# Four stages of an attention and feed-forward program: preparation moved into a running stage, attention side work rescheduled, expert weights loaded earlier

### What is the reference?

```python
x = x + _L0_xattn_ref(ctx, ctx, _layernorm(x), ssm_kernel, D, 8)      # long convolution
x = x + _L0_ffn_ref(_layernorm(x), norm_w, w_gv, w_out)               # quantised feed-forward
x = x + _L1_xattn_ref(_layernorm(x), ctx, ctx, Wq, bq, Wk, bk, Wv, bv, Wo, bo)
x = x + _L1_ffn_ref(_layernorm(x), w_gate, w_shared_up, w_shared_down, w_up, w_down)

def _L1_xattn_ref(query, key, value, ...):       # (16, 256, 512): 16 heads of 16 over 256 features
    q, k, v = heads(query^T Wq^T + bq), heads(key^T Wk^T + bk), heads(value^T Wv^T + bv)
    attn = softmax(q k^T / 16)                   # 512 x 512 for each head
    return (merge(attn v) Wo^T + bo)^T

def _L1_ffn_ref(x, ...):                         # 4096 tokens, 64 experts, 6 of them for each token
    s = sigmoid(x w_gate); choose top 6; weights w = s / sum(s)
    routed = sum over the chosen e of w_e * (silu(g) * v) w_down[e],  (g, v) = x w_up[e]
    return shared(x) + routed
```

### What was edited?

Three groups of edits. `attention_weights` is removed: `bit_ffn` now loads the attention weights and biases, takes each tile's statistics on VectorE two tiles later, turns the weights on TensorE ahead of the last tile's hidden part and copies them on ScalarE; WT and the biases are held for the whole program, and earlier stages use WT as scratch. In attention the output addition (w), the sums (p) and the moments (e) are placed in three steps, the projections and the second value product one step later, the first half of the last sums ahead of the turning of the maxima, and the first batch's pieces are ordered so that the first half of the heads is stored and loaded before the second. In `route` the weights of every fourth expert are loaded to buffers of their own, and `experts` loads the others to three rotating ones.

```diff
     def tile_stats(self, dve, n, count, group=1):
+        self.tile_sums(dve, n, group)
+        self.tile_moments(dve, n, count, group)
+    def tile_sums(self, dve, n, group=1):
         v = self.nc.vector
         v.memset(self.hold[:, :], 0.0)
         for s in range(group):
             i = v.bn_stats(self.stats[:, s, :], at(self.X, n + s))
         i.then_inc(self.tiles, 1)
+    def tile_moments(self, dve, n, count, group=1):
+        v = self.nc.vector
         dve.wait_ge(self.tiles, self.STEPS * count + 1)
         v.memset(self.hold[:, :], 0.0)
         for s in range(group):
...
+            for i, n in enumerate(("Wq", "Wk", "Wv", "Wo")):
+                sp.dma_start(raw[:, i, :, :], a["L1_xattn_" + n].rearrange("(t p) f -> p t f", p=P)).then_inc(raw_in, 16)
+            for t, n in ((bq, "bq"), (bk, "bk"), (bo, "bo"), (bv, "bv")):
+                for j in range(CT):
+                    sp.dma_start(t[:, j:j + 1], a["L1_xattn_" + n][j * P:(j + 1) * P].rearrange("(p a) -> p a", a=1)).then_inc(b_in, 16)
...
+            def stats(n):
+                dve.wait_ge(S["x_done"], n + 2)
+                norm.tile_stats(dve, n, n)
...
                 product(n, s, 1)
                 maximum(n, s, 1)
+                if type(n) is not int or n >= 2:
+                    stats(n - 2)
                 product(n, s, 2)
...
             back(NT - 2, 0)
+            stats(NT - 2)
             back(NT - 1, 1)
+            stats(NT - 1)
+            norm.finish_vector(dve)
+            dve.wait_ge(pb_done, 1)
+            nc.vector.tensor_tensor(bo[:, :], bo[:, :], pb, ALU.add).then_inc(bo_done, 1)
+            dve.wait_ge(bo_done, 1)
...
+            for i in range(4):
+                act.wait_ge(turn_done, i + 1)
+                nc.scalar.copy(WT[:, i, :, :], pw[i]).then_inc(turned, 1)
             h_out(NT - 1, 1)
+            norm.finish_scalar(act)
...
+            pe.wait_ge(raw_in, 64)
+            for i in range(4):
+                pe.wait_ge(S["vg_free"], 2 + 4 * NT - 1 + i % 2)
+                for k in range(CT):
+                    for o in range(CT):
+                        ins = nc.tensor.transpose(pw[i][:, k, o * P:(o + 1) * P], raw[:, i, o, k * P:(k + 1) * P], ident[:, :])
+                ins.then_inc(turn_done, 1)
             h_in(NT - 1, 1)
             for half in range(2):
                 down(NT - 1, 1, half)
+            pe.wait_ge(turned, 4)
+            pe.wait_ge(b_in, 16 * 4 * CT)
+            for o in range(CT):
+                for k in range(CT):
+                    ins = nc.tensor.matmul(pb[:, o:o + 1], WT[:, 3, k, o * P:(o + 1) * P], bv[:, k:k + 1], start=(k == 0), stop=(k == CT - 1))
+            ins.then_inc(pb_done, 1)
...
-def attention_weights(nc, a, norm, ident, WqT, WkT, WvT, WoT, bq, bk, bo):
...
-            norm.all_tiles(dve)
-            norm.finish_vector(dve)
-            for i, t in enumerate((WqT, WkT, WvT, WoT)):
-                dve.wait_ge(t_done, i + 1)
-                nc.vector.tensor_copy(t[:, :, :], pt[i][:, :, :]).then_inc(t_out, 1)
...
-    PIECES = ("q0", "Q0", "q1", "Q1", "k0", "K0", "k1", "K1")
+    PIECES = ("q0", "Q0", "k0", "K0", "q1", "Q1", "k1", "K1")
-    SIDE = {0: ("l0", "v0"), 1: ("o0", "a0"), 2: ("v1", "g3", "n0"), 3: ("a1",), 4: ("q0", "d0"), 5: ("Q0",), 7: ("q1",), 8: ("Q1", "t0"),
-            9: ("s0",), 10: ("k0",), 11: ("K0",), 12: ("u0",), 13: ("k1", "g0"), 14: ("K1",), 18: ("r0",), 20: ("y0",), 21: ("w0", "g1"),
-            23: ("y1",), 24: ("w1",), 29: ("g2",)}
+    SIDE = {0: ("l0", "v0"), 1: ("o0", "a0"), 2: ("g3", "n0"), 3: ("v1",), 4: ("a1", "d0"), 5: ("q0",), 6: ("Q0",), 8: ("q1",),
+            9: ("Q1", "t0"), 10: ("s0",), 11: ("k0",), 12: ("K0",), 13: ("u0",), 14: ("k1", "g0"), 15: ("K1",), 18: ("r0",), 20: ("y0",),
+            21: ("w0", "g1"), 22: ("p0",), 23: ("y1", "e0"), 24: ("w1",), 25: ("p1",), 26: ("e1",), 29: ("g2",)}
...
+    def paired(b):
+        return type(b) is int and b == 0
+    def place(b, kind, j):
+        key = int(kind in "kK")
+        return 2 * j + key if paired(b) else 2 * key + j
...
-            for i in range(4):
-                store(0, i, i + 1, 16 * (i + 1))
-            load(0, 0)
-            load(0, 1)
+            for half in range(2):
+                for i in (2 * half, 2 * half + 1):
+                    store(0, i, i + 1, 16 * (i + 1), paired=True)
...
-                    wait(dve, S["qk_mm"], 4 * b - 2)
+                    wait(dve, S["qk_mm"], 3 if type(b) is int and b == 1 else 4 * b - 2)
...
                     nc.vector.scalar_tensor_tensor(x, pmisc[:, :], bo[:, j:j + 1], x, ALU.add, ALU.add).then_inc(S["x_done"], 1)
+                elif kind == "p":
                     dve.wait_ge(S["x_done"], CT * b + j + 1)
-                    norm.tile_stats(dve, CT * b + j, CT * b + j)
+                    norm.tile_sums(dve, CT * b + j)
+                elif kind == "e":
+                    norm.tile_moments(dve, CT * b + j, CT * b + j)
...
-                    av(b, s, U - 1, 0)
                     av(b, s, U - 1, 1)
                     return
...
                 if h % 2 == 1 and u > 0:
                     av(b, s, u - 1, h // 2)
+                if n == STEPS - 1:
+                    av(b, s, u, 0)
...
+            for i in range(KEPT):
+                sp.dma_start(wu0[:, i, :, :], a["L1_ffn_w_up"][KEEP * i].rearrange("(k p) h -> p k h", p=P)).then_inc(S["kept"], 16)
+                sp.dma_start(wd0[:, i, :], a["L1_ffn_w_down"][KEEP * i]).then_inc(S["kept"], 16)
...
-                sp.dma_start(wu[:, s, :, :], wup[e].rearrange("(k p) h -> p k h", p=P)).then_inc(w_loaded[s], 16)
-                sp.dma_start(wd[:, s, :], wdown[e]).then_inc(w_loaded[s], 16)
+                if s > 0:
+                    sp.dma_start(wu[:, s - 1, :, :], wup[e].rearrange("(k p) h -> p k h", p=P)).then_inc(w_loaded[s - 1], 16)
+                    sp.dma_start(wd[:, s - 1, :], wdown[e]).then_inc(w_loaded[s - 1], 16)
```

More of the change, by code:

```diff
@@ L273, with ssm_attention @@
 WC = W1C + W2C
-def ssm_attention(nc, kpad, qT, cT, arena, gv, wo, tern, sums_out, scales):
+def ssm_attention(nc, kpad, qT, cT, arena, gv, wo, tern, sums_out, scales, scratch):
     NB4 = LT * B
@@ L284, in ssm_attention @@
         spill = st.sb("spill", [P, 2, B, WRAPPED])
-        wf, wqf = st.sb("wf", [P, 2, 4, L]), st.sb("wqf", [P, 4 * L])
-        wq, wide = wqf[:, :].bitcast(BF16).rearrange("p (s i d) -> p s i d", s=2, i=4), wqf[:, 0:WC * P]
+        wf, wqf = st.sb("wf", [P, 2, 4, L]), scratch[:, :, :, :].rearrange("p i k o -> p (i k o)")
+        wq, wide = wqf.bitcast(BF16).rearrange("p (s i d) -> p s i d", s=2, i=4), wqf[:, 0:WC * P]
         sums, tot, rs = st.sb("sums", [P, WC]), st.sb("tot", [P, 2]), st.sb("rs", [P, 2])
@@ L528, in _, with transpose_out @@
             add(H0 - 1, LT - 1)
-def transpose_out(nc, x, qT, X, ident, identb, tern, w1T, w2T, norm):
+def transpose_out(nc, x, qT, X, ident, identb, tern, w1T, w2T, scratch, norm):
     XS = 4
@@ L536, in transpose_out @@
         norm = norm(st)
-        xin, wq = st.sb("xin", [P, XS, CT, L]), st.sb("wq", [P, 2, 4, L], BF16)
+        xin = st.sb("xin", [P, XS, CT, L])
+        wq = scratch[:, :, :, :].rearrange("p i k o -> p (i k o)").bitcast(BF16).rearrange("p (s i d) -> p s i d", s=2, i=4)
         pt = [st.ps(f"pt{i}", [P, L]) for i in range(2 * CT)]
@@ L683, in next_id, with bit_ffn @@
     return next(_ids)
-def bit_ffn(nc, X, mean, rstd, residual, norm_w, w1T, s1, w2T, s2, identb, rows, side):
+def bit_ffn(nc, a, X, mean, rstd, residual, w1T, s1, w2T, s2, ident, identb, rows, side, WT, biases):
+    norm_w = a["L0_ffn_norm_w"]
+    bq, bk, bo = biases
     HT = F2 // P
@@ L707, in bit_ffn @@
         blank, blank_made, blanked = st.sb("blank", [P, ROW]), st.sem("blank_made"), st.sem("blanked")
+        raw, bv = st.sb("raw", [P, 4, CT, C]), st.sb("bv", [P, CT])
+        raw_in, b_in, turn_done, turned, pb_done, bo_done = (st.sem(n) for n in "raw_in b_in turn_done turned pb_done bo_done".split())
+        norm = Norm(nc, st, X, mean, rstd)
+        pw = [p[:, :].rearrange("p (k o) -> p k o", k=CT) for p in (*pg, *pv)]
+        pb = px[:, 0, 0:2 * CT].bitcast(F32)
         block = st.block()
@@ L729, in _ @@
             sp.wait_ge(blanked, 16 * 9)
+            sp.wait_ge(b_in, 16 * 4 * CT)
         @block.vector
@@ L1146, in context, with store @@
                 sp.dma_start(cx[:, :, :], ctx[bass.ds(b, 1), :, :].rearrange("a (t p) l -> p (a t) l", p=P)).then_inc(S["cx_loaded"], 16)
-            def store(s, i, ready, done):
-                w, t = i // 2, i % 2
+            def store(s, i, ready, done, paired=False):
+                t, w = (i // 2, i % 2) if paired else (i % 2, i // 2)
                 sp.wait_ge(S["split"], ready)
-                sp.dma_start(scr[s, w, :, t * P:(t + 1) * P, :].rearrange("r p l -> p r l"), prt[:, t, :, :]).then_inc(S["stored"], 16)
```

(64 more changed lines are left out.)

2 lines of the change are left out of this document (1 added, 1 removed).

### What does the profiler show before the change?

The page is one execution under the profiler, slowest core; times in us unless marked ns, Lnnn a source line. Parts: engine busy times, 40 slices in busy tenths (PEclk is TensorE's granted clock), DMA queues, the critical chain, the costliest instruction groups (busy, mean ns, idle before and its releaser), DMA issues. The chain is left out here.

```text
span 2939.6 us, 38781 instructions
## 1 busy us (share of the span) xinstructions
PE 2358.2 (80%) x10792; PEld 1127.5 (38%) x10792; DVE 1763.1 (60%) x3696; ACT 1176.8 (40%) x1618; POOL 1240.5 (42%) x1737
## 2 busy tenths in 40 slices
PE   5999975888888369999999999999885675489882
PEld 4766654344444112222222222222223443255551
DVE  7999997666665666666666666666632344144441
ACT  5323513444434115555555555555562111133230
POOL 3777760344343112333333333333212777455552
PEclk9999997999999669999999999999997677699996
DMA  6433507970000166555555555555511652599997
GB/s 243 131 106 116 166 23 261 311 262 0 0 0 0 47 98 99 104 105 104 109 105 107 102 102 102 106 103 102 95 35 56 250 207 96 147 278 284 274 265 151
DMA packets 255873, 385.84 MB, mean 131 GB/s; under 512 B 36707, under 2 KB 144739, under 8 KB 253712
## 3 DMA queue, kind: packets, MB, share of 16 engines
q1 hardware_dynamic: 205520, 276.78, 37.6%
q0 software_dynamic: 50240, 107.80, 14.7%
HBM read 215.49 MB, written 202.10 MB: 142 GB/s over the span
## 5 line engine op out<-in xcount | busy, mean ns | idle before, releaser
L1234 DVE TENSOR_REDUCE att_mx<-att_pm 128x1 f32<-128x512 f32 x1024 | 641.8, 684 | 410.8 <-PE att_pm L1430 404.5
L1349 ACT ACTIVATE att_pT<-att_pex 128x1024 f32<-128x1024 f32 x512 | 525.1, 1028 | 466.9 <-PE att_pex L1464 466.7
L1430 PE MATMUL att_pm<-att_ks,att_qs 96*128 96x512 bf16 x1024 | 404.8, 396 | 80.3 <-DVE att_mx L1234 39.9
L1464 PE MATMUL att_pex<-att_qs,att_ks 99*128 99x512 bf16 x1024 | 386.9, 385 | 4.6 <-DMA att_qs<-att_mrow 2.8
L448 PE MATMUL ssm_y<-arena 128*128 128x288 f32 x1280 | 325.9, 413 | 37.6 <-POOL arena L390 16.8
L1263 POOL TENSOR_TENSOR att_pad<-att_zero 128x1 f32<-128x1 f32 x112 | 21.4, 191 | 674.1 <-ACT att_on L1322 556.2
L1430 PEld LDWEIGHTS att_pm<-att_ks,att_qs 96*128 96x128 bf16 x1024 | 99.6, 97 | 493.5 <-DVE att_mx L1234 417.0
L448 PEld LDWEIGHTS ssm_y<-arena 128*128 128x128 f32 x1280 | 241.4, 192 | 121.8 <-POOL arena L390 21.3
L1447 PE MATMUL att_pav<-att_pT,att_va 128*32 128x512 f32 x2048 | 272.2, 608 | 15.7 <-ACT att_on L1322 13.9
L1560 POOL DMA_INDIRECT slot_rows<-route_xr,route_target x192 | 186.9, 974 | 96.2 <-issue 56.8
L865 ACT ACTIVATE ffn_th<-ffn_pg,ffn_cc 128x512 f32<-128x512 f32 x128 | 88.0, 687 | 246.1 <-PE ffn_pv L917 246.1
(11 more groups left out here) (249 smaller groups left out, 3830.8 us busy)
## 6 DMA issues: line engine op xcount, KB each, us to landing
slot_rows<-ffn_blank SPq DMA_DIRECT2D x8, 4616.0 KB, 43.1
moe_xg<-slot_rows SPq DMA_DIRECT2D x64, 577.0 KB, 11.1
qk_parts<-att_prt SPq DMA_DIRECT2D x64, 384.0 KB, 2.5
att_qs<-qk_parts SPq DMA_DIRECT2D x192, 128.0 KB, 4.6
att_ks<-qk_parts SPq DMA_DIRECT2D x192, 128.0 KB, 7.7
ssm_wf<-in_L_ffn_w_gv SPq DMA_DIRECT2D x16, 1024.0 KB, 6.8
weighted<-att_on POOLq DMA_DIRECT2D x64, 256.0 KB, 4.8
moe_wu<-in_L_ffn_w_up SPq DMA_DIRECT2D x64, 256.0 KB, 6.7
```

Of the source, the lines that this page charges most:

```text
L1234: nc.vector.tensor_reduce(mx[:, c:c + 1], pm[c % 2][:, :], AX.X, ALU.max).then_inc(S["mx_out"], 1)
L1349: nc.scalar.activation(pT[:, u % 2, h, :, :], pex[h % 2][:, :, :], ACT.Exp, scale=SCALE).then_inc(S["ex_out"], 1)
L1430: nc.tensor.matmul(pm[c % 2][:, :], qs[0:KS, s, j, q * P:(q + 1) * P], ks[0:KS, s, j, :], start=True, stop=True).then_inc(S["mx_mm"], 1)
L1464: mm = nc.tensor.matmul(pex[h % 2][:, k, :], ks[0:KS + PARTS, s, GH * (u // 2) + h, key * P:(key + 1) * P], qs[0:KS + PARTS, s, GH * (u // ...
```

### How fast was the old version?

| what | before |
| --- | --- |
| time, median of 3 runs (lowest to highest) | 2945.09 us (2943.82 to 2953.09) |
| the profiled execution: its time, its span | 2941.27 us, 2939.6 us |
| PE, DVE, ACT, POOL busy, share of the span | 80%, 60%, 40%, 42% |
| granted TensorE clock, mean, of full speed | 0.925 |
| stretch 1330 to 2260 us (attention, steady): PE, DVE, ACT busy | 810.3, 549.6, 506.9 of 930 us |
| stretch 2600 to 2700 us (experts): PE busy, transfers | 88.8 of 100 us, 280 GB/s |
| statistics of four tiles together, start to next start | 961.16 to 964.92 us |
| PE waits for expert weights in 2440 to 2900 us | 5.5 us, 6 times |

### Faster or slower?

Change in run time: -2.9%.

The changed kernel takes 2861.78 us (median of 4 runs, 2861.07 to 2862.31) against 2944.45 us before (4 runs, 2943.26 to 2953.09): a ratio of 0.9713, 95% interval 0.9694 to 0.9732, or 82.7 us less. The forecast was 2875 us, range 2852 to 2900. The profiled execution took 2862.31 us, its span is 2860.5 us (2939.6 before).

A forecast was written before the change was run, and what follows sets the result against it. TensorE was taken to bound the feed-forward and set the pace in steady attention. Savings of 30 (stage between), 9 (attention's start), 27 (steady attention) and 4 (experts) sum to 70 us from 2945.1, giving 2875 us, range 2852 to 2900.

The forecast's parts named there:

- The spread of the addition and the statistics: Steady attention: cutting VectorE's one block into three pieces gives back half of TensorE's 31.1 us wait for row maxima, 15 us.
- The other two waits: Steady attention: TensorE's waits for the values' copies (11.6 us) and maxima arithmetic (11.2 us) mostly go, 10 + 9 us.
- the steady part: Attention's steady batches, paced by TensorE: 2.8 us a batch saved, some returning, so 1.8 us for 15 batches, 27 us.
- The stage between: Between feed-forward and attention: the 38.2 us gap shrinks to 8 us, other statistics hide in the feed-forward; 30 us saved.
- Attention's start: First projection's stores and loads: loading the first half after two stores brings the first score product about 10 us earlier; 9 us saved.
- Experts: Experts' stage: a quarter of the weights arrives earlier, against TensorE's 5.5 us wait for weights; 4 us saved.
- The feared path: Statistics delay 32 feed-forward tiles (64 us), exponentials wait in 16 batches (32 us): 2971 us; slower given 0.02.

### Why was the prediction right, and where its terms were off?

The time fell by 82.7 us where 70 were forecast. The main cause is two changes of about equal size: VectorE's work in attention was cut into pieces, which alone made 15 of the 16 batches 33.0 us shorter, and the stage between feed-forward and attention was dissolved, which lets attention's first transfer be issued 29.7 us earlier.

The spread of the addition and the statistics. The forecast read TensorE's wait for row maxima (31.1 us in 900 us) as the price of one long block on VectorE and expected three pieces to give back half. The mechanism is right and the size too small. With the spread alone in the kernel of before the time fell by 35.6 us, and 15 batches of attention by 33.0 us, from 1068.4 to 1035.4; the wait went from 32.9 to 5.9 us, less by five sixths instead of a half, and the other 6.0 us are busy time of TensorE for the same products, in part because its clock fell to half twice in those batches before and not once with the spread. With it alone undone in the changed kernel the time rose by 29.1 us, the 15 batches by 32.3 us, and the wait was 30.6 us. VectorE was busy only 64% of these batches (683 of 1068 us); what mattered was one stretch of 2.1 us in which it took no maximum while two score buffers filled. The Trainium skill, Perfetto Trace Analysis, section Optimizing Scalar/DVE Operations, says that where VectorE is not saturated but causes bubbles on other engines, breaking up instructions may let work be completed sooner. This case's traces agree for a group of instructions: 32.9 against 5.9 us of waiting, with the instructions themselves unchanged.

The other two waits. The forecast let the later second value product and the sums ahead of the turning remove most of 22.8 us in 12 batches, with a part returning. For the sums that step failed. The wait for the arithmetic on the maxima went (13.8 us in 15 batches), but one for the stored maxima row came (12.9 us), because the maxima row needs its time to be turned, copied and stored, and one half of the sums less now covers it. With the sums put back the kernel took 2854.8 us against 2861.8, the 15 batches 1030.3 against 1033.5 us, and TensorE's idle time in them stayed the same (67.3 and 67.8 us): the move bought nothing. The later value product did remove its wait of 14.1 us, but the wait for the copy of the sums' output grew from 10.4 to 16.1 us, a return that the forecast did not name. With the value product and the projections put back the kernel took 16.3 us more, 8.9 of the 13.9 us in the batches as idle time of TensorE; between two kernels that both have the sums behind the turning the later steps brought 5.1 us. Together the two edits added little on top of the spread: 1035.4 us with the spread alone, 1033.5 with all.

So the forecast's 27 us for the steady part became 34.9, and that it came so near is in part luck: too little was expected of the spread and too much of the two moves. The forecast also counted 12.3 batches in 900 us where a batch took 71.2 us, which makes 12.6; this changes little.

The stage between. The forecast let the gap from the last addition to attention's first transfer shrink from 38.2 to 8 us, 30 us less. The gap is now 5.1 us from the start of the last addition (963.39 to 968.46; 38.9 before), and the stretch from the last turning of feed-forward tokens to that transfer went from 67.9 to 33.6 us, 34.3 less. With the stage put back attention's first transfer is issued 29.3 us later; the kernel took 35.5 us more, but what lies above the 29.3 arose behind that transfer, in stretches that this edit does not touch. The statistics cost the feed-forward nothing: from its first to its last turning it took 422.6 us before and 422.2 after, since they fit in an idle stretch of VectorE, which fell from 1.46 to 0.34 us and still ends with ScalarE; one tile's took 1.1 us where 1.6 were estimated. But the last turning came 4.7 us later after the change, so the net gain of 29.7 us meets the forecast's 30 by some luck. Most of it was there before the feed-forward began: the first products of the long convolution start at 76.5 instead of 73.1 us. The three kernels without the new weight buffer in the early stages reach that last turning at 929.9 to 931.3 us, the five with it at 931.4 to 935.4 us. So part of the 4.7 us can be chance; no run isolated it.

Attention's start. Nine us were forecast from loading the first half of the heads after two stores. The first score product comes 31.7 instead of 41.9 us after the first transfer, and the first maxima row 9.4 us earlier. No run undid this order alone. But the two kernels with the old order need 96.9 and 98.1 us to that row and all six with the new one 86.8 to 88.0, among them the one with the stage between put back (88.0), so the gain goes with the order and not with the dissolved stage.

Experts. Four us were forecast, and the stage takes 7.5 us less. With routing and experts put back the kernel took 2.7 us more and the stage 1.9 us more. TensorE's wait for weights was 5.5 us before, 1.9 us in that kernel with its old code for the experts, and none in the changed one. So the moved weights give about 2 us, and the rest of this stage's gain is not explained.

The three terms that carry the sum, the stage between, attention's start and the steady part, came out as 34.3 less 4.7, 9.4 and 34.9 us against 30, 9 and 27. The feared path, statistics that delay each feed-forward tile and exponentials that wait 2 us in each batch, did not come in the first part and came at 0.9 us a batch instead of 2 in the second.

### What carries over to other kernels?

Where the engine that sets the pace waits for an engine that is not full, look for the longest stretch in which the latter does other work, and compare it with what the buffers between them hold. Cutting that stretch of 2.1 us so that the awaited instruction stands between the pieces took away 27 of 32.9 us of waiting here, and needed no faster instruction. Before filling a wait with work from behind it, read what that work was hiding: half of the last sums moved from in front of one wait into another of the same size.

### What did the runs show of the hardware?

TensorE's clock fell for short stretches inside attention, although its mean was 0.99 to 1.00, and a wait can cost more than its length that way. In the kernel with the addition and statistics back in one step a wait of 1.49 us ended at 1251.21; these are the windows around its end and behind it (us, busy us and instructions of PE, PEld, DVE, ACT, POOL, granted clock, DMA share, GB/s):

```profile
1250.00:1252.00 2.00, 0.79 (x3) 0.29 (x4) 1.74 (x5) 0.86 (x1) 0.00 (x0) 1.00 0.03 8
1252.00:1253.00 1.00, 1.00 (x10) 0.16 (x8) 0.95 (x2) 0.55 (x1) 0.00 (x0) 0.94 0.00 0
1253.00:1254.00 1.00, 1.00 (x5) 0.13 (x2) 0.00 (x0) 0.48 (x1) 0.00 (x0) 0.50 0.03 8
1254.00:1255.00 1.00, 1.00 (x4) 0.30 (x2) 0.61 (x1) 0.00 (x0) 0.00 (x0) 0.50 0.00 0
1255.00:1256.00 1.00, 1.00 (x4) 0.27 (x3) 0.77 (x2) 0.33 (x1) 0.00 (x0) 0.50 0.00 0
1256.00:1257.00 1.00, 1.00 (x8) 0.36 (x10) 0.91 (x2) 0.76 (x2) 0.00 (x0) 0.85 0.00 0
1257.00:1258.00 1.00, 1.00 (x9) 0.11 (x2) 0.40 (x1) 0.95 (x1) 0.00 (x0) 1.00 0.03 8
```

A clock of 0.50 is the lower of the engine's two levels, 1.2 GHz of 2.4. The score products there took 0.61 to 0.63 us instead of 0.39. The same wait in other batches of that run was followed by no such stretch: leaving out the first microseconds, the 15 batches had three such stretches in this trace, two in the kernel before, four with the projections put back, two and one in the kernels whose attention is that of the changed one (with the stage and with the experts put back), and none in the changed kernel itself, with the spread alone and with the sums put back. So they come to some batches and not to others with the same waits.

All twelve came behind waits of TensorE. In the kernel before each came behind a wait of 1.49 us for a maximum. In the kernel with the block two came behind such a wait and one behind a wait of 1.62 us for the maxima row. In the kernels with the stage and with the experts put back they came behind waits for the maxima row of 1.95, 1.55 and 1.17 us, and with the projections put back behind such waits of 0.88 to 1.38 us, with a wait of about 1 us for the values' copy close behind them. In the two kernels with the addition spread and the sums behind the turning the waits for a maximum are 0.5 us at most and only one for the maxima row is over 1 us (1.1), and they have no such stretch; the changed kernel has waits for the maxima row of up to 1.3 us and has none either. That the sums ahead of the turning, with the waits for the maxima row that they brought, made such stretches more likely is suggested by this and not shown.

They are one reason why an undone edit cost more than the waits that it brought back (32.3 us against 24.7 for the block): there TensorE was busy 973.0 us for the products that took 965.8 in the changed kernel.

The Trainium skill, TensorE: Matmul & The Clock Gate, section What's actually happening, says that K, which sets the share of clock pulses let through, takes only two values, full and half. These windows agree: 0.50 and 1.00, with values between only where a window holds a change.
